# Graph transformer and two-hop graph attention on 8 cores: new instruction orders, the code check ahead of the V projections, 512-column score matmuls, and every fourth mask on GpSimd

**Profiler page.** How to read it: one execution, slowest core, us unless ns; L and a number is a source line. 1 busy time by engine, 2 the same in 40 slices (tenths; PEclk the granted TensorE clock), 3 DMA queues, 4 the chain that set the end, 5 groups by cost and what they waited for, 6 DMA issues and landing times.

```text
span 138.9 us, 2678 instructions; the slowest of 8 cores (134.3 to 138.9 us)
## 1 busy us (share of the span) xinstructions
PE 109.8 (79%) x1010; PEld 82.4 (59%) x1010; DVE 99.4 (72%) x259; ACT 77.2 (56%) x177; POOL 36.2 (26%) x55
## 2 busy tenths in 40 slices
PE   6959759979994995699699988968546688999900
PEld 6947447557543554356459866957434467898900
DVE  0406756374989879989951795579998999698390
ACT  3034941515155444636958949996696657949310
POOL 4208959110001000142060086107200226052000
PEclk9999977975899999999999999999999999999995
DMA  3996995000000000000000000000000000001101
GB/s 90 188 266 80 297 298 206 0 0 5 0 0 0 5 0 7 0 0 5 2 0 5 0 2 0 0 0 2 5 0 0 0 0 0 2 5 38 42 30 55
DMA packets 2593, 5.67 MB, mean 41 GB/s; under 512 B 400, under 2 KB 1680, under 8 KB 2448
## 3 DMA queue, kind: packets, MB, share of 16 engines
q1 hardware_dynamic: 2576, 5.45, 15.0%
HBM read 4.93 MB, written 0.52 MB: 39 GB/s over the span
## 4 chain that ended last, share of the span: by engine, by line
PE 47%; DVE 29%; issue 8%; DMA 6%; ACT 3%; POOL 3%; SPq 1%; DVEq 0%
PE bank L478 11%; PE pair L553 7%; DMA adj_in<-in_adj_t 6%; PE pair L542 5%; PE pair L460 5%; PE pair L436 5%; DVE hid L790 4%; DVE hid L785 4%; DVE stat L743 4%; PE bank L410 3%; DVE summed_in L739 3%; DVE row_max L653 3%; DVE heads_qk L754 3%; PE bank L553 3%; POOL hidden_bias L218 3%
## 5 line engine op out<-in xcount | busy, mean ns | idle before, releaser
L302 ACT ACTIVATE probs<-pair 128x1024 f32<-128x1024 f32 x16 | 15.5, 1020 | 17.6 <-PE pair L464 17.6
L653 DVE TENSOR_REDUCE row_max<-pair 128x4 f32<-128x1024 f32 x16 | 19.0, 1220 | 8.7 <-PE pair L436 8.7
L247 POOL TENSOR_TENSOR resid<-heads_qk,rows 128x256 f32<-128x256 f32 x12 | 11.6, 968 | 47.6 <-DVE heads_qk L754 47.6
L671 DVE SCALAR_TENSOR_TENSOR probs_one<-adj_in,probs 128x1024 f32<-128x1024 int32 x16 | 19.6, 1249 | 2.0 <-ACT probs L302 1.2
L460 PE MATMUL pair<-heads_qk 32*128 32x256 f32 x128 | 10.7, 418 | 4.0 <-DVE row_max L653 4.0
L478 PE MATMUL bank<-probs,v_base 128*32 128x256 f32 x128 | 10.6, 402 | 3.1 <-DVE mixed L732 2.3
L553 PE MATMUL pair<-w_late,hid 128*128 128x128 f32 x96 | 11.8, 276 | 0.5 <-ACT hid L342 0.5
L553 PEld LDWEIGHTS pair<-w_late,hid 128*128 128x128 f32 x96 | 11.3, 192 | 0.9 <-ACT hid L342 0.8
L436 PE MATMUL pair<-heads_qk 32*128 32x256 f32 x128 | 10.1, 433 | 2.1 <-ACT heads_qk L285 1.6
L542 PE MATMUL pair<-heads_qk,w_late 128*128 128x256 f32 x48 | 11.7, 383 | 0.0
L739 DVE TENSOR_TENSOR summed_in<-pair,resid 128x256 f32<-128x256 f32 x12 | 5.0, 419 | 8.7 <-PE pair L553 4.4
(11 more groups left out here) (117 smaller groups left out, 225.1 us busy)
## 6 DMA issues: line engine op xcount, KB each, us to landing
adj_in<-in_adj_t SPq DMA_DIRECT2D x1, 1024.0 KB, 8.2
w_late<-in_w_late SPq DMA_DIRECT2D x1, 768.0 KB, 16.9
rows<-in_rows SPq DMA_DIRECT2D x1, 704.0 KB, 15.6
w_late<-in_w_late SPq DMA_DIRECT2D x1, 512.0 KB, 12.9
x_tok<-in_x_tok SPq DMA_DIRECT2D x1, 512.0 KB, 13.4
out_t<-x_tok SPq DMA_DIRECT2D x4, 128.0 KB, 2.0
x_t<-in_x_t SPq DMA_DIRECT2D x1, 384.0 KB, 4.6
wv<-in_w_v SPq DMA_DIRECT2D x1, 256.0 KB, 8.7
```

The source lines that it names most:

```text
L247: nc.gpsimd.tensor_tensor(resid[b][:], unit[b], over_tokens(ROW_G[n]), ALU.mult).then_inc(resid_step, 1)
L302: nc.scalar.activation(probs[:, b % 2, q, :], pair[at % 3][:].rearrange("p g i -> p (g i)"), ACT.Exp).then_inc(exp_done, 1)
L653: nc.vector.tensor_reduce(row_max[:, b % 2, c, 2 * half:2 * half + 2, :].rearrange("p g j -> p (g j)"), pair[at % 3][:].rearrange("p g (j ...
L671: nc.vector.scalar_tensor_tensor(out=heads(probs_one[:, q, :]), in0=code, scalar=1.0, in1=src, op0=ALU.is_equal, op1=ALU.mult).then_inc(ma ...
```

**Timings so far.**

- time, median of 3: 140.84 us (140.78 to 144.48)
- time of the profiled execution: 140.65 us
- its span, slowest core (core 1): 138.9 us
- spans of the 8 cores: 134.3 to 138.9 us
- mean granted TensorE clock, cores: 0.948 to 0.994
- busy: TensorE matmul: 109.8 us (79%)
- busy: VectorE: 99.4 us (72%)
- busy: ScalarE: 77.2 us (56%)
- busy: GpSimd: 36.2 us (26%)

**Reference program.**

```python
# layer 0, a graph transformer (8 heads of 16, 4 relations)
q, k = heads(x @ Wq + bq), heads(x @ Wk + bk)
attn = softmax(q @ k.T / sqrt(16), axis=-1)
out = sum(einsum(attn * (adj == r), heads(x @ Wv[r] + bv[r])) for r in range(4))
x = ln(x + merge(out) @ Wo + bo)
x = ln(x + gelu(x @ W1 + b1) @ W2 + b2)
# layer 1, two hops of graph attention, then a feed-forward part
for W, a in ((W1, a1), (W2, a2)):
    Wh = h @ W
    e = leaky_relu(Wh @ a[:128] + (Wh @ a[128:]).T, 0.2)
    h = softmax(where(adj > 0, e, -9e15), axis=1) @ Wh
h = ln(x + h)
return ln(h + relu(h @ w_ff1 + b1) @ w_ff2 + b2)
```

**Change tried.**

1. The flag's inputs come first: `sum_odd` runs behind the scores of batches 0 and 1 and ahead of the V projections, of which only that of batch 0 stays ahead of the branch. `hide` moves on GpSimd from first place to behind the first mask product; the start's warming matmuls go from 20 to 9.
2. `scores_t` handles the two heads of a group in one matmul of 512 columns instead of two of 256. For that the maxima are transposed per head (4 transposes for a batch instead of 2), and the selector becomes a tile of ones.
3. The last of the four masks of each batch is a product of the exponentials with a tile `is_one` (0 or 1) on GpSimd.
4. `keep_wh` copies only the edge column out of PSUM for batches 1 to 3, and `weigh` reads the rest from PSUM.
5. All engines have new orders, and `SETS` too. ScalarE's holds four pairs of `gelu_table` and `exp_table` instead of two.

```diff
-SETS = (("S", 0, 0), ("S", 0, 1), ("S", 1, 0), ("T", 0, 0), ("S", 1, 1), ("T", 0, 1), ("S", 2, 0), ("T", 1, 0),
-        ("S", 2, 1), ("T", 1, 1), ("S", 3, 0), ("T", 2, 0), ("S", 3, 1), ("T", 2, 1), ("T", 3, 0), ("T", 3, 1))
+SETS = (("S", 0, 0), ("S", 0, 1), ("S", 1, 0), ("S", 1, 1), ("T", 0, 0), ("T", 0, 1), ("S", 2, 0), ("S", 2, 1),
+        ("T", 1, 0), ("T", 1, 1), ("S", 3, 0), ("S", 3, 1), ("T", 2, 0), ("T", 2, 1), ("T", 3, 0), ("T", 3, 1))
...
+                def mask_last(b):
+                    q = QUADS - 1
+                    pool.wait_ge(exp_done, QUADS * (b + 1))
+                    if b > 0:
+                        pool.wait_ge(pv_mm, QUADS * b)
+                    heads = lambda t: t.rearrange("p (h i) -> p h i", h=GRP)
+                    nc.gpsimd.tensor_tensor(heads(probs_one[:, q, :]), heads(probs[:, b % 2, q, :]),
+                                            is_one[:, b:b + 1, :].broadcast_to([128, GRP, N]),
+                                            ALU.mult).then_inc(last_masked, 1)
+                def tell_ones():
+                    pool.wait_ge(adj_in_sem, 16)
+                    nc.gpsimd.tensor_scalar(is_one[:], adj_in[:, :, NC - 1, :], 1.0, None,
+                                            ALU.is_equal).then_inc(ones_told, 1)
+                    pool.wait_ge(ones_told, 1)
...
# GpSimd's order
-                spread_a(); hide(); value_weights(); split_max(0); join_rows(); residual(0, 0); residual(1, 0)
-                residual(2, 0); residual(3, 0); split_max(1); split_max(2); split_max(3); residual(0, 1)
...
+                spread_a(); split_max(0); value_weights(); tell_ones(); split_max(1); join_rows(); residual(0, 0)
+                residual(1, 0); residual(2, 0); mask_last(0); residual(3, 0); hide(); split_max(2); residual(0, 1)
+                mask_last(1); split_max(3); mask_last(2); residual(0, 2); residual(1, 1); mask_last(3); residual(2, 1)
...
# TensorE
                 def sum_odd():
                     pe.wait_ge(odd_counted, 1)
-                    pe.wait_ge(v_ready, B)
+                    pe.wait_ge(qk_ready, B)
...
-                    for j in range(2):
-                        for g in range(4):
-                            two = slice(32 * g, 32 * g + 32)
-                            nc.tensor.matmul(banks[g][:, N * j:N * j + N], heads_qk[b][two, 2, 128 * c:128 * c + 128],
-                                             heads_qk[b][two, j, :], start=True, stop=False)
-                        for g in range(4):
-                            two = slice(32 * g, 32 * g + 32)
-                            last = nc.tensor.matmul(banks[g][:, N * j:N * j + N], sel[two, j, :], max_t[b][two, :],
-                                                    start=False, stop=True)
+                    for g in range(4):
+                        two = slice(32 * g, 32 * g + 32)
+                        nc.tensor.matmul(banks[g], heads_qk[b][two, 2, 128 * c:128 * c + 128],
+                                         heads_qk[b][two, 0:2, :].rearrange("p j i -> p (j i)"), start=True, stop=False)
+                    for g in range(4):
+                        two = slice(32 * g, 32 * g + 32)
+                        last = nc.tensor.matmul(banks[g], ones_bf[two, :], max_t[b][two, :, :].rearrange(
+                            "p j i -> p (j i)"), start=False, stop=True)
...
-                keep_busy(20)
-                project(0); scores(0, 0); project(1); project(2); scores(0, 1); project(3); scores(1, 0)
-                make_values(0); make_values(1); turn_max(0); make_values(2); scores_t(0, 0); make_values(3)
-                scores(1, 1); sum_odd(); scores_t(0, 1)
+                keep_busy(9)
+                project(0); scores(0, 0); project(1); scores(0, 1); project(2); scores(1, 0); project(3); scores(1, 1)
+                turn_max(0); sum_odd(); make_values(0); scores_t(0, 0)
                 pe.wait_ge(flag_ready, 1)
...
# ScalarE's order
-                exp_unit(3, 2); exp_unit(3, 3); inverse_std(1, 0); gelu_table(); hidden_act(0, 0, 0)
...
+                exp_unit(1, 0); exp_unit(1, 1); exp_unit(1, 2); inverse_std(0, 0); exp_unit(1, 3); keep_turned(0, 0)
+                gelu_table(); hidden_act(0, 0, 0); max_copy(2); hidden_act(0, 0, 1); exp_table(); exp_unit(2, 0)
+                inverse_denominators(1); exp_unit(2, 1); exp_unit(2, 2); max_copy(3); exp_unit(2, 3)
...
# VectorE
                 def keep_wh(b, h):
                     dve.wait_ge(wh_mm[h], b + 1)
-                    nc.vector.tensor_copy(wh_all[b][:].rearrange("p c d -> p (c d)"),
-                                          X_BANK[b][:, 0:NC * WHC]).then_inc(wh_kept[h], 1)
+                    if b == 0:
+                        nc.vector.tensor_copy(wh_all[b][:].rearrange("p c d -> p (c d)"),
+                                              X_BANK[b][:, 0:NC * WHC]).then_inc(wh_kept[h], 1)
+                    else:
+                        nc.vector.tensor_copy(wh_all[b][:, :, D], wh_bank(b)[:, :, D]).then_inc(wh_kept[h], 1)
...
-                reduce_max(1, 0, 0); reduce_max(1, 0, 1); keep_values(0); keep_values(1); keep_values(2)
-                keep_values(3); reduce_max(1, 1, 0); reduce_max(1, 1, 1); check_codes()
+                reduce_max(1, 0, 0); reduce_max(1, 0, 1); reduce_max(1, 1, 0); check_codes()
```

More of the change, by code:

```diff
@@ L35 @@
 COL_SCALE = COL_QK + 2
-COL_SEL = COL_SCALE + 2
-NCOLS = COL_SEL + 2
+NCOLS = COL_SCALE + 2
 ROW_BO, ROW_B2, ROW_BFF2 = 0, 1, 2
@@ L98, in build @@
         wv, bvb = sb("wv", [128, R + 1, D]), sb("bvb", [128, R + 1, D])
-        sel = sb("sel", [128, 2, 128], BF16)
+        ones_bf = sb("ones_bf", [128, 128], BF16)
         x_t, x_tok = sb("x_t", [128, B, N]), sb("x_tok", [128, B, NC, D])
@@ L103, in build @@
         hidden_bias = sb("hidden_bias", [128, B, NC, N], BF16)
+        is_one = sb("is_one", [128, B, N], BF16)
         odd_sum, flag = sb("odd_sum", [128, 1]), sb("flag", [128, 1], I32)
@@ L108, in build @@
         row_max = sb("row_max", [128, 2, NC, 4, 2])
-        max_parts = sb("max_parts", [128, 2, NC, 4, 32], BF16)
-        max_t = L("max_t", [128, N], BF16)
+        max_parts = sb("max_parts", [128, 2, NC, 2, 4, 32], BF16)
+        max_t = L("max_t", [128, 2, N], BF16)
         probs, probs_one = sb("probs", [128, 2, QUADS, 1024]), sb("probs_one", [128, QUADS, 1024])
@@ L141, in build @@
         late_in = sems("late_in", 2)
-        const_ready, sel_ready, ones_ready, pads_ready = (sem(n) for n in (
-            "const_ready", "sel_ready", "ones_ready", "pads_ready"))
+        const_ready, ones_ready, pads_ready = (sem(n) for n in ("const_ready", "ones_ready", "pads_ready"))
         q_bias_ready, proj_mm, qk_ready, v_mm, v_ready, vw_ready, base_ones = (sem(n) for n in (
@@ L152, in build @@
         abc_ready, prep_mm, prep_kept, row_sums = (sem(n) for n in ("abc_ready", "prep_mm", "prep_kept", "row_sums"))
+        last_masked = sem("last_masked")
+        ones_told = sem("ones_told")
         resid_step = sem("resid_step")
@@ L164, in build, with wh_bank @@
             "more_added"))
+        def wh_bank(b):
+            return X_BANK[b][:, 0:NC * WHC].rearrange("p (c d) -> p c d", c=NC)
         def max_bank(b):
@@ L222, in spread_a @@
                 def spread_a():
+                    pool.wait_ge(cols_in, 16)
                     for n in range(2):
@@ L294, in max_copy @@
                     act.wait_ge(maxt_mm, b + 1)
-                    nc.scalar.copy(max_t[b][:], max_bank(b)[:, 0:N]).then_inc(maxt_ready, 1)
+                    nc.scalar.copy(max_t[b][:].rearrange("p j i -> p (j i)"), max_bank(b)[:, 0:2 * N]).then_inc(maxt_ready, 1)
                 def exp_unit(b, q):
@@ L381, in _ @@
-                hidden_act(0, 1, 1); hidden_act(1, 1, 0); hidden_act(1, 1, 1); inverse_std(2, 2); inverse_std(3, 2)
-                keep_turned(2, 2); inverse_std(0, 3); keep_turned(3, 2); inverse_std(1, 3); hidden_act(2, 1, 0)
-                hidden_act(2, 1, 1); hidden_act(3, 1, 0); hidden_act(3, 1, 1); inverse_std(2, 3); inverse_std(3, 3)
+                keep_qk(0); keep_qk(1); count_odd(); keep_qk(2); keep_qk(3); max_copy(0); exp_unit(0, 0)
+                exp_unit(0, 1); exp_unit(0, 2); exp_unit(0, 3); max_copy(1); inverse_denominators(0); keep_prepared()
@@ new lines, in _ @@
+                exp_unit(1, 0); exp_unit(1, 1); exp_unit(1, 2); inverse_std(0, 0); exp_unit(1, 3); keep_turned(0, 0)
+                gelu_table(); hidden_act(0, 0, 0); max_copy(2); hidden_act(0, 0, 1); exp_table(); exp_unit(2, 0)
+                inverse_denominators(1); exp_unit(2, 1); exp_unit(2, 2); max_copy(3); exp_unit(2, 3)
+                inverse_std(0, 1); exp_unit(3, 0); exp_unit(3, 1); keep_turned(0, 1); exp_unit(3, 2); exp_unit(3, 3)
+                inverse_std(1, 0); inverse_denominators(2); keep_turned(1, 0); edges_in(0, 0); gelu_table()
@@ new lines, in _ @@
+                hidden_act(1, 0, 0); exp_table(); exps(0, 0); inverse_std(2, 0); inverse_denominators(3)
```

(107 more changed lines are left out.)

40 lines of the change are left out of this document (10 added, 30 removed).

**Predicted.** The prediction saw a wait for the V weights behind GpSimd's bias at the start and busy VectorE, with TensorE close behind, in the middle: 140.8 - 5 - 3 + 1.5 = 134.3 us, range 129.5 to 140.

**After the run.** The kernel now needs 6.5% less time.

The kernel after takes 131.81 us (median of 4, 130.89 to 132.01); its time is 0.9348 of the kernel before, with a 95% interval of 0.9273 to 0.9423, which is 9.2 us of 140.84.

The account below looks back on a forecast made before the run.

Parts of the forecast that it names:

- The start: GpSimd's bias moved back at the start: V weights ready some 5 us earlier; of about 7 us, 5 counted as lasting.
- The masks: VectorE in the middle: four masks of 1.249 us leave it, 5.0 us in all; 3 us net gain with the copies.
- the shorter copies: VectorE's copies of the hops, in the middle: may save another 1 us, within the 3 us net gain.
- The estimate of 2.9 us: The mask product on GpSimd, scaled from 730 ns for a quarter of the size: 4 x 0.73 = 2.9 us.
- the way to a slower kernel: Middle: GpSimd's products and bias beside VectorE slow each other, eating the start's gain; 142 us, chance 0.09 (over 2% slower).
- The late stages: Stages after attention: they keep their work and their order is only shifted; nothing counted in the sum.
- The table loads: ScalarE: two more pairs of table loads, 4 x 1.283 = 5.1 us, counted as 1.5 us lost.
- The wide matmuls: TensorE's score matmuls: same columns streamed, row groups already overlap, so well under 1 us gained.

**Why the prediction was right, and which of its terms were not.**

The prediction was 134.3 us, faster by 6.5; the kernel took 131.81 us, 0.9348 of before. The direction and the range held, but two terms of the sum were wrong, with opposite signs: 3 us were counted for masks and copies that gave next to nothing, and nothing for the order of the late stages, which gave most. So it is partly luck that the sum came within 2.5 us.

**The main cause is the new orders of the stages on all engines.** A kernel with the new orders and every operation as before (all masks on VectorE, 256-column score matmuls, full copies), in which GpSimd's hiding bias waits for batch 0's four masks, took 130.45 us, 0.9133 of before (0.898 to 0.929). That is the whole gain: 10.4 us by the times, and no operation was changed. The profile shows two parts of it:

- Fuller first half. Between 20 and 40 us VectorE was busy 12.7 us before, 18.7 after, and 18.2 in the kernel with the orders alone. Between 40 and 70 us ScalarE was busy 17.1, 22.3 and 23.6 us. GELU, statistics and first edges of the early batches run among the late batches' attention, so less is left behind the last attention matmul. This matmul starts at about 72 us on the slowest core of both kernels; from there to the end it is 66.1 to 67.6 us on the cores of the kernel before, 57.0 to 58.6 after, and 57.7 to 58.1 with the orders alone. TensorE had 49.9 us of work left there before and 45.4 after, VectorE 49.9 and 44.3.
- Less loss of clock. Before, the slowest core was granted 0.77 of the full TensorE clock between 20 and 40 us, and 0.50 between 30 and 35 us. After, it had 1.00 there. Cores with a mean clock of 0.99 or more spanned 133.7 to 134.4 us in the kernel before, 125.9 to 128.9 after, and 127.3 to 128.5 with the orders alone. So some 6 of the 10.4 us are there at full clock, and the other 4 are clock that the slowest core lost before. It is a comparison of cores, so the split is rough. What makes a core lose the clock is not shown: one core of the kernel before waited for the V weights as well (TensorE busy 0.73 of 2.5 us from 17.5 us on) and kept it.

**The start: right as a wait, over-sized for what was tested.** Predicted: with the bias moved back the V weights come some 5 us earlier, and 5 us last to the end. The V weights came 3.5 us earlier (14.48 for 17.99 us) and the first transposed scores 5.6 us earlier. In the kernel before, with GpSimd's order alone changed so that the bias ran where VectorE had no masks, the time was 138.94 us, 0.9743 (0.958 to 0.991), 3.6 us. The kernel after with the bias first again took 135.51 us, 0.9546, so lost 2.8 us by the ratios and 3.7 by the times. The bias's place is thus worth some 3 us, not 5; the other part of the step, the V projections put behind the transposed scores, was not run alone. In the old orders it seems to come from the clock alone: in all executions with the bias moved only two cores kept a mean clock of 0.99 or more, and they spanned 134.7 and 135.3 us, no less than such cores of the kernel before (133.7 to 134.4). In the new orders part of it is clock too: with the bias first, the one core that kept its clock over the wait spanned 130.2 us, the others 131.1 to 133.2, and the cores of the kernel after 126.9 to 130.0.

**The masks: the failed step.** Predicted: 5.0 us leave VectorE, of which 3 are net gain with the shorter copies. Little left it: sixteen masks took 19.6 us before and 20.6 in the new orders, twelve took 18.7 after. A mask that ran beside GpSimd's product took 3.22 instead of 1.2 us, and a second one 2.28. The shorter copies did save what was forecast, 3.2 us before and 1.6 after, with 0.3 us given back by the scaling that now reads PSUM. With the masks back on VectorE and the bias held behind the first four, the kernel took 129.82 us, 0.9123 (0.892 to 0.932): the product on GpSimd is worth nothing at best, and by the middle values costs 2 to 3 us. The estimate of 2.9 us for it was near (2.1 us undisturbed, 2.45 in the mean); what was missing was its effect on VectorE. The prediction had named this, two engines that slow each other, only as the way to a slower kernel.

**The late stages: the other failed step.** Predicted: they keep their work and their order is only shifted, so nothing. Measured beside each other, the kernel before with the bias moved alone took 138.94 us and the one with all the new orders and no changed operation 130.45: 8.5 us are the rest of the orders'. They are not won within the attention. Its last matmul starts at 68.2 to 69.5 us in the first and at 69.4 to 71.6 us in the second, no earlier, but then 66.9 to 68.1 us follow in the first and 57.7 to 58.1 in the second. So it does not hold that a shifted order is worth nothing: work moved forward, into the attention, shortens what follows it.

**The table loads.** Predicted: 1.5 us lost to two more pairs. They are there, eight loads of 1283 ns, 10.3 us, instead of four. They belong to the new orders, and these gain with them included; what the loads cost by themselves was not measured.

**The wide matmuls** were predicted at well under 1 us; with them and the shorter copies the kernel was 0.6 us faster than without (129.82 and 130.45 us, less than the spread), which agrees.

**What the product did do.** Put back on VectorE with nothing else changed, the masks made the kernel slower, 137.02 us. This looks like a gain of 5 us from the product, and is not. The mask that came back met the hiding bias, 7 us long on GpSimd, and took 5.5 us on seven of eight cores; TensorE, waiting behind it, was busy 0.41 of 5 us, and its clock fell to 0.50 in the next 5. The eighth core, where the mask had started first, spanned 126.6 us against 132.7 to 135.5. One added wait removes the collision and the loss. In the kernel after, the product stands ahead of the bias in GpSimd's order and took the place of the fourth mask, so the bias began only at 29.34 us and stretched no mask of batch 0.

The Trainium skill, SBUF — State Buffer, section "SBUF: two separate sides", says that VectorE and GpSimd share a pair of ports as an exclusive lock and not as split bandwidth: a VectorE operation with two SBUF inputs and a GpSimd operation that reads SBUF exclude each other, and the later one blocks. By that rule the trace agrees for the product: 2.15 us of waiting, then 1.1 us of mask. The mask has two SBUF inputs; the row maxima, read from PSUM, took 1.23 us beside the bias, as ever. The other way round it agrees too: the last product, begun 0.03 us after a mask, took 3.17 instead of 2.12 us, and the bias, begun while a mask ran, 8.07 instead of 7.09. The Trainium skill says in the same place that the lock lasts the whole instruction. Here the measurement differs in the bias: it ran from 27.69 to 34.78 us and a mask pair begun at 28.01 was through at 34.40. The first of the pair took 5.25 us and ended at 33.26, so by its usual 1.2 us it was let in at about 32.1, well before the bias's recorded end, which is itself rough on GpSimd.

Open: how the orders' 8.5 us fall on single moves, what the shorter warming at the start is worth, and how exactly the gain splits between order and clock; no run changed the orders one engine at a time or held the clock.

**What to carry to other kernels.**

Before moving an elementwise operation from VectorE to GpSimd, look at what VectorE runs at that time: an operation with two SBUF inputs waited here for the other engine, 2 us for the product and 4.3 us for the bias. A long GpSimd operation with slack belongs behind the two-input work of VectorE, by a semaphore if its place in the order does not ensure it; here that was worth about 7 us (137.02 against 129.82). Price a new order by what it leaves behind the last matmul of the bulk: here that stretch went from some 67 to some 58 us, while the bulk ended no sooner. When one run of an experiment is slower than its theories allow, compare the cores of that one execution, since the core that escaped shows both the cause and its price.

**What was unexpected of the hardware.**

- A mask of 1.2 us took 5.5 us beside a GpSimd operation of 7.1 us with one SBUF input of int32, and not the full 7.1 us.
- A stall of 5.5 us on TensorE costs again: at the granted clock of 0.50 the 512-column score matmul took 1214 ns, and 587 at full clock.
- The same program took 126.6 us on one core and 132.7 to 135.5 us on the seven others in one execution, by whether a mask began before or after the bias (25.15 and 27.55 us on the one core; on one of the others, 134.9 us, the second of the masks began at about 27.8, behind the bias of 26.75).
